# Matmuls without a reader in the start of the kernel, and another table of slots

## The chip, the cores and the metric

One core of one Trainium2 chip. The metric is the device time of one execution in microseconds; the kernel before took 924.21 us (median of 3 runs, 923.58 to 925.59).

## What is computed

A transformer layer on x of 8 batches x 512 tokens x 256 features. First a layer norm and differential attention, 16 heads of two score maps each (32 maps of 512 x 512, head size 8):

```
q, k = rope(ln(x) @ Wq.T), rope(ln(x) @ Wk.T); v = ln(x) @ Wv.T
attn = softmax(q1 k1 * s) v - lam * softmax(q2 k2 * s) v
x = x + (rms_norm(attn) * gamma * (1 - lambda_init)) @ Wo.T
```

Then a gated feed-forward with weights quantised to -s, 0, s:

```
x = x + (silu(ln(x) @ w1q.T) * (ln(x) @ w3q.T)) @ w2q.T
```

## The kernel before

A batch has 8 quads of 4 score maps, and a quad has 8 slots. In each slot TensorE computes two score tiles (read by VectorE, which takes the row maxima, L848), 18 slots ahead of two transposed score tiles (read by ScalarE, which takes the exponentials, L709). The products with v are added up over four of the eight slots of the next quad. The dense jobs (q and k of the next batch, output projection and feed-forward of the earlier ones) are strewn between these by the table `PLAN`, which names the slots of a batch (0 to 63) at which each job and each of its readers is put; every engine goes through the same slots in its fixed order, and the seven PSUM banks are dealt out from the same table. Ahead of slot 0 of the first batch come the scaling of the weights, q, k and v of that batch, and the lead: its first 18 slots of row maxima. `keep_busy` issues matmuls whose result nobody reads; before the change it is used only in the tail.

Of the kernel before, what the change touches and what calls it, by code (L numbers as in the profile page):

```python
# [29 lines left out]
B, T, E = 8, 512, 256  # L30
# [3 lines left out]
NT = T // P  # L34
# [3 lines left out]
NB = -(-HIDDEN // HB)  # L38
HPAD = HB * NB
QUADS = 2 * H // 4  # L40
SLOTS = 8
# [24 lines left out]
AHEAD = 18  # L66
# [4 lines left out]
Last = namedtuple("Last", "diff sq sum ms inside rms rms_in")  # L71

PLAN = {
    "OT": tuple(8 * k + 1 for k in range(QUADS)), "MT": tuple(8 * k + 2 for k in range(QUADS)),
    "out": tuple(8 * k + 2 for k in range(QUADS)), "max_rows": tuple(8 * k + 3 for k in range(QUADS)),
    "copy_o": tuple(8 * k + 7 for k in range(QUADS)),
    "X1T": (6, 8), "xh_high": (7, 9), "xh_low": (8, 10),
    "QK": (11, 13, 15, 19), "raw": (12, 14, 16, 20), "cast": (21, 21, 35, 35),
    "V": (29, 31), "v": (30, 32),
    "AT": (17, 18), "attn_high": (18, 19), "attn_low": (19, 20),  # L80
    "OP": (21, 23), "residual": (23, 25),
    "X2T": (30, 32), "x2_high": (31, 33), "x2_low": (32, 34),
    "A": (35, 39, 45, 49, 53, 59), "tanh": (36, 40, 46, 50, 54, 60), "gate_a": (37, 41, 47, 51, 55, 61),
    "B": (37, 43, 47, 51, 55, 61), "gate_b": (38, 44, 48, 52, 56, 62), "g_high": (38, 44, 48, 52, 56, 62),
    "g_low": (39, 45, 49, 53, 57, 63),
# [3 lines left out]
    "split": tuple(8 * k + 6 for k in range(QUADS)),  # L89
    "normalise": (3, 11, 19, 32, 38, 43, 51, 59),  # L90
    "rope": (14,) * 6 + (22,) * 4 + (31,) * 4 + (37,) * 2,
    "down_weights": (4, 7, 11),
}
LAST = {
# [14 lines left out]
def on(name, t, i):  # L109

    plan = LAST if i == B and name in LAST else PLAN
    return [n for n, slot in enumerate(plan[name]) if slot == t]


def _banks():

    free = [0.0] * 7
    tables = []
    for turn in range(5):
        bank, last = {}, turn == 4  # L120
        for t in range(8 * QUADS):
            items = [("S", (2 * (t + AHEAD) + j) % TILES, t + 1.0 + 0.4 * j) for j in range(2) if not last or 2 * (t + AHEAD) < TILES]
            items += [("ST", 2 * t + j, t + 0.9 + 0.4 * j) for j in range(2)]
            items += [(name, n, PLAN[READ[name]][n] + 0.5) for name, cat in CATEGORY.items() for n in on(name, t, 0)
                      if not last or cat != "pre"]
            for name, n, end in items:
                x = min(range(6 if last and t >= LAST_VALUES[0] - 3 else 7), key=lambda x: free[x])
                bank[name, n] = x
                free[x] = end
        free = [f - 8 * QUADS for f in free]  # L130
        tables.append(bank)
    after = {("OT", 0): 4, ("AT", 0): 5, ("OT", 1): 0, ("AT", 1): 4, ("OP", 0): 0, ("OP", 1): 1, ("X2T", 0): 2, ("X2T", 1): 4}
    after |= {("DN", n): (1, 2, 3, 5)[n] for n in range(NT)}
    after |= {(name, m): (2 * m + "AB".index(name)) % 3 for name in "AB" for m in range(NB)}
    return tables[3], tables[4], after, {("DN", n): 3 + n for n in range(NT)}


BANK, ENDING, AFTER, STORED = _banks()
SPARE = 6
PRE_USED = {("X1T", c): c for c in range(EC)} | {("QK", j): 2 + j for j in range(4)} | {("V", h): 6 + h for h in range(2)}  # L140
# [24 lines left out]
def build(nc, x, wqk, wv, wo, w1, w3, w2, rope, ident_in, pads, lam_in, gamma_in, out):  # L165
    with ExitStack() as ctx:
        def sb(name, shape, dt):
            return ctx.enter_context(nc.sbuf_tensor(name, shape, dt))
# [4 lines left out]
        def sem(name):  # L173
            return ctx.enter_context(nc.semaphore(name))
# [42 lines left out]
        raw = sb("raw", [P, 4, T], F32)  # L217
# [6 lines left out]
        max_rows = sb("max_rows", [MAX_ROWS, 2, P], F16)  # L224
# [59 lines left out]
        setup = sem("setup")  # L284
# [9 lines left out]
        vo_unit = sem("vo_unit")  # L294
        vo_split = sem("vo_split")
        xh_high = sem("xh_high")
        attn_high = sem("attn_high")
# [60 lines left out]
        def max_slot(m, j):  # L358

            return 2 * (1 - m % 2) + j  # L360
# [145 lines left out]
        def _(pe):  # L506
            last_on_bank = {}

            def take_bank(name, n, b):

                x = SPARE if name == "O" else bank_number(name, n, b)
                if x in last_on_bank:
                    used, value = released(*last_on_bank[x])
                    wait(pe, used, value)
                last_on_bank[x] = (name, n, b)
                return banks[x]

            def transposed_scores(b, q, m):
                if m == 0:
                    sem_q = shift_loaded[q % 2]  # L520
                    pe.wait_ge(sem_q, 128 * b + 32 * (q // 2) + 32)
                chunk, pair = m // 2, m % 2
                for j in range(2):
                    bank = take_bank("ST", 16 * q + 2 * m + j, b)
                    rows = slice(ROWS * (2 * pair + j), ROWS * (2 * pair + j) + ROWS)
                    pe.matmul(bank[:, :], k_stack[rows, q, chunk * P:chunk * P + P],  # L526
                              q_stack[rows, q, :], start=True, stop=True).then_inc(st_ready, 1)

            def scores(b, q, m):
                if m == 0:  # L530
                    pe.wait_ge(stack_loaded[q], 32 * b + 32)
                tile = m // 2
                for j in range(2):
                    bank = take_bank("S", 16 * q + 2 * m + j, b)
                    rows = slice(ROWS * max_slot(m, j), ROWS * max_slot(m, j) + ROWS)
                    pe.matmul(bank[:, :], q_stack[rows, q, tile * P:tile * P + P],  # L536
                              k_stack[rows, q, :], start=True, stop=True).then_inc(s_ready, 1)
# [96 lines left out]
            def keep_busy(n):  # L634

                for _ in range(n):
                    pe.matmul(o_bank[:, :], wqk_parts[:, 0, 0, 0, :], wqk_parts[:, 0, 0, :, :], start=True, stop=True)

            def iteration(i, att, pre, post, down):
                for t in range(8 * QUADS):  # L640
                    k, m = t // 8, t % 8
                    u = t + AHEAD
                    if u < 8 * QUADS and att:
                        scores(i, u // 8, u % 8)
                    if u >= 8 * QUADS and pre:
                        scores(i + 1, u // 8 - QUADS, u % 8)
                    if att:
                        transposed_scores(i, k, m)
                    if m in PV_SLOTS and (att if k else post and i < B):
                        values(*((i, k - 1) if k else (i - 1, QUADS - 1)), PV_SLOTS.index(m))  # L650
                    if i == B - 1 and t in LAST_VALUES:
                        values(B - 1, QUADS - 1, LAST_VALUES.index(t))
                    for name, cat in CATEGORY.items():
                        for n in on(name, t, i):
                            if runs(cat, name, n, att, pre, post, down):
                                b, q = job_batch(cat, name, n, i)
                                dense(name, q, b)
                                if (name, n, i) == ("OP", 1, B):
                                    keep_busy(14)
                                if (name, n, i) == ("X2T", 1, B):  # L660
                                    keep_busy(5)
                    if i == B and t == 0:
                        values(B - 1, QUADS - 1, NT - 1)
# [9 lines left out]
            for j in range(4):  # L673
                pe.wait_ge(qk_split, 2 if j < 2 else 4)
                dense("QK", j, 0)

            pe.wait_ge(wv_summed, 1)
            pe.matmul(o_bank[:, 3:4], ones[:, :], abs_sums[:, 3:4], start=True, stop=True).then_inc(scale_ready, 1)
            pe.wait_ge(vo_split, 2)
            for h in range(2):  # L680
                dense("V", h, 0)
            pe.wait_ge(abs_done, 5)
            pe.matmul(o_bank[:, 0:5], ones[:, :], abs_sums[:, 0:5], start=True, stop=True).then_inc(scale_ready, 1)
            for m in range(SLOTS):
                scores(0, 0, m)
            for m in range(3):
                scores(0, 1, m)
            dense("MT", 0, 0)
            for u in range(SLOTS + 3, AHEAD):
                scores(0, u // 8, u % 8)  # L690
            iteration(0, True, True, False, False)
            pe.wait_ge(vo_split, 4)
            pe.wait_ge(ternary, 7)
# [643 lines left out]
```

## Time and profile before

| | before |
|---|---|
| median of 3 runs | 924.21 us |
| the profiled execution, its time | 928.4 us |
| its span | 925.5 us |
| granted TensorE clock, mean | 0.957 |
| TensorE busy | 837.4 us, 90% |
| VectorE busy | 831.7 us, 90% |
| ScalarE busy | 716.9 us, 77% |
| GpSimd busy | 639.9 us, 69% |

The shares are means over the whole span. The kernel has a start (0 to about 61 us), eight batches of attention with the dense jobs between, and a tail, and each has a share of its own. The granted clock is a share of TensorE's full speed: 1.00 is 2.4 GHz, 0.50 is 1.2 GHz.

### The profile page before, as it was taken

The numbers are of one execution on the slowest core, as the hardware profiler recorded it, in microseconds if no ns is written. First come the engines' busy times: TensorE is split into PE (matmuls) and PEld (weight loads), VectorE is DVE, ScalarE is ACT, GpSimd is POOL, SyncE is SP. The second block draws the span as 40 slices with busy tenths as digits, with TensorE's granted clock in tenths as the row PEclk, the third lists the DMA queues.
The fourth block names the chain that finished last, engine by engine and source line by source line (L and its number), as shares of the span: only waits on it lengthen the run. The fifth ranks groups of instructions, "written<-read, shape, count | busy, mean of one in ns | idle before, by whom it ended". The sixth has DMA issues, their size and how long they took to land.

```text
span 925.5 us, 17781 instructions
## 1 busy us (share of the span) xinstructions
PE 837.4 (90%) x5979; PEld 304.7 (33%) x5979; DVE 831.7 (90%) x1551; ACT 716.9 (77%) x1379; POOL 639.9 (69%) x1230
## 2 busy tenths in 40 slices
PE   4459878999989999999989999899989999999998
PEld 2212322233333423333333433333323433333355
DVE  6897899998999999999999999999999999999455
ACT  2126888888978898788988898788978899888933
POOL 1298785688757886588857886588757886536733
PEclk9556999999999999999999999999999999999999
DMA  6400022101220121102220121101320120100010
GB/s 208 159 24 2 36 87 61 27 17 61 64 70 2 59 92 47 36 2 78 85 71 1 58 93 41 42 2 58 104 70 1 59 93 24 36 2 25 1 47 23
DMA packets 43500, 47.89 MB, mean 52 GB/s; under 512 B 5990, under 2 KB 35986, under 8 KB 43410
## 3 DMA queue, kind: packets, MB, share of 16 engines
q1 hardware_dynamic: 43410, 46.76, 16.0%
q8 instruction: 48, 0.79, 0.3%
q14 instruction: 42, 0.34, 0.1%
HBM read 29.45 MB, written 17.30 MB: 51 GB/s over the span
## 4 chain that ended last, share of the span: by engine, by line
PE 53%; DVE 25%; ACT 12%; issue 5%; POOL 3%; DMA 1%; SPq 1%; DVEq 0%; POOLq 0%
DVE row_max L848 15%; PE o_bank L550 13%; PE bank L536 9%; ACT probs L709 8%; PE bank L608 8%; PE bank L568 4%; PE bank L526 4%; PE bank L556 4%; PE bank L617 4%; PE bank L575 3%; DVE x1n L914 2%; DVE stats L867 2%; ACT x_res L773 2%; DVE o_scaled L862 1%; PE bank L595 1%
## 5 line engine op out<-in xcount | busy, mean ns | idle before, releaser
L848 DVE TENSOR_REDUCE row_max<-bank 128x1 f32<-128x512 f32 x1024 | 642.8, 681 | 46.7 <-PE bank L536 45.2
L709 ACT ACTIVATE probs<-bank 128x512 f32<-128x512 f32 x1024 | 559.9, 603 | 92.8 <-PE bank L526 82.2
L526 PE MATMUL bank<-q_stack,k_stack 32*128 32x512 f16 x1024 | 252.9, 394 | 27.9 <-DVE row_max L848 13.4
L550 PE MATMUL o_bank<-probs,v_sb 128*17 128x512 f32 x2016 | 271.1, 610 | 0.0
L536 PE MATMUL bank<-k_stack,q_stack 32*128 32x512 f16 x1024 | 215.9, 401 | 27.4 <-DVE row_max L848 22.6
L536 PEld LDWEIGHTS bank<-k_stack,q_stack 32*128 32x128 f16 x1024 | 51.1, 91 | 282.5 <-ACT probs L709 123.3
L1215 POOL TENSOR_TENSOR o_rms<-o_ms,minus_half 128x8 f32<-128x8 f32 x62 | 103.2, 1664 | 4.9
L608 PE MATMUL bank<-x2T,t 128*114 128x512 f16 x384 | 100.7, 389 | 2.7 <-DVE gate L906 0.2
L526 PEld LDWEIGHTS bank<-q_stack,k_stack 32*128 32x128 f16 x1024 | 63.3, 91 | 86.7 <-DVE row_max L848 38.7
L1230 POOL TENSOR_TENSOR gT<-x1n,gT 114x512 f16<-114x512 f32 x48 | 55.6, 1159 | 29.7 <-ACT gT L778 29.7
L1198 POOL TENSOR_TENSOR o_diff<-o_scaled 128x128 f32<-128x128 f32 x62 | 28.4, 458 | 47.1 <-DVE o_scaled L862 47.1
L608 PEld LDWEIGHTS bank<-x2T,t 128*114 128x114 f16 x384 | 43.2, 130 | 43.1 <-ACT probs L709 10.4
L550 PEld LDWEIGHTS o_bank<-probs,v_sb 128*17 128x17 f32 x2016 | 33.5, 95 | 58.6 <-issue 48.9
L568 PE MATMUL bank<-xhT,wqk_parts 128*128 128x512 f16 x192 | 47.7, 388 | 2.1 <-DVE xhT L880 2.1
L556 PE MATMUL bank<-ident,o_sb 128*128 128x128 f32 x256 | 43.7, 295 | 2.8 <-ACT o_sb L738 0.9
L1171 POOL TENSOR_TENSOR var_eps<-mean_var,eps 128x4 f32<-128x4 f32 x15 | 3.0, 203 | 60.3 <-DVE mean_var L876 60.3
L738 ACT ACTIVATE o_sb<-o_bank,o_scale 128x512 f32<-128x512 f32 x63 | 44.4, 704 | 0.0
L906 DVE SCALAR_TENSOR_TENSOR gate<-x_res,bank 114x512 f32<-114x512 f32 x48 | 32.5, 678 | 11.1 <-ACT x_res L773 11.1
L773 ACT ACTIVATE x_res<-bank,half 114x512 f32<-114x512 f32 x48 | 33.5, 699 | 10.3 <-PE bank L608 10.2
L617 PE MATMUL bank<-t,gT 114*128 114x256 f16 x336 | 41.2, 273 | 0.0
L747 ACT COPY max_rows<-bank 32x128 f16<-32x128 f16 x64 | 16.2, 253 | 30.7 <-PE bank L582 30.4
L914 DVE SCALAR_TENSOR_TENSOR x1n<-gate,bank 114x512 f32<-114x512 f32 x48 | 32.6, 679 | 6.0 <-PE bank L608 5.4
(154 smaller groups left out, 996.4 us busy)
## 6 DMA issues: line engine op xcount, KB each, us to landing
q_stack<-stack_q SPq DMA_DIRECT2D x64, 128.0 KB, 2.2
k_stack<-stack_k SPq DMA_DIRECT2D x64, 128.0 KB, 2.3
x_pre<-in_x SPq DMA_DIRECT2D x8, 512.0 KB, 4.0
stack_q<-parts SPq DMA_DIRECT2D x8, 512.0 KB, 2.8
stack_k<-parts SPq DMA_DIRECT2D x8, 512.0 KB, 3.2
x_res<-in_x SPq DMA_DIRECT2D x8, 512.0 KB, 4.0
out<-x SPq DMA_DIRECT2D x7, 512.0 KB, 2.9
stack_q<-parts SPq DMA_DIRECT2D x8, 256.0 KB, 3.4
```

Source lines behind the costliest of these rows:

```text
L526: pe.matmul(bank[:, :], k_stack[rows, q, chunk * P:chunk * P + P], q_stack[rows, q, :], start=True, stop=True).then_inc(st_ready, 1)
L536: pe.matmul(bank[:, :], q_stack[rows, q, tile * P:tile * P + P], k_stack[rows, q, :], start=True, stop=True).then_inc(s_ready, 1)
L550: mm = pe.matmul(sums[32 * slot:32 * slot + VD + 1, :], v_sb[:, b % 2, c, head, :], probs[:, q % 2, c, slot, :], start=(c == 0), stop=(c = ...
L556: t = pe.transpose(d[:, n * P:n * P + P], src(n), idn)
L568: mm = pe.matmul(d[:, :], wqk_parts[:, w, c, n, :], xhT[:, a, c, :], start=(c == 0 and (w, a) == PASSES[0]), stop=(c == EC - 1 and (w, a) ...
L608: mm = pe.matmul(d[0:HB, :], t13[:, "AB".index(name), c, n * HB:n * HB + HB], x2T[:, part, c, :], start=(c == 0 and part == 0), stop=(c == ...
L617: mm = pe.matmul(d[:, 0:E], gT[:, part, m, n * P:n * P + P], t2[:, m, :], start=(m == 0 and part == 0), stop=(m == NB - 1 and part == 1))
L709: act.activation(probs[:, q % 2, chunk, 2 * pair + j, :], job_bank("ST", 16 * q + n, b)[:, :], ACT.Exp, scale=exp_unit).then_inc(exp_done, 1)
L773: act.activation(th[:, m % 2, :], job_bank("A", m, b)[0:HB, :], ACT.Tanh, scale=half[0:HB, 0:1]).then_inc(tanh_done, 1)
L848: dve.tensor_reduce(row_max[:, q % 2, m // 2, max_slot(m, j):max_slot(m, j) + 1], job_bank("S", 16 * q + 2 * m + j, b)[:, :], AX.X, ALU.ma ...
L1215: pool.tensor_tensor(o_rms[:, :], o_ms[:, :], minus_half[:, :], ALU.pow).then_inc(o_step, 1)
L1230: pool.tensor_tensor(gT[:, 1, m, :], g[:, m % 2, :], gT[:, 0, m, :], ALU.subtract).then_inc(glo_done, 1)
```

## The change

Six calls of `keep_busy` are added on TensorE: 36 matmuls behind q and k of the first batch, 6 in front of its v, 13 behind the second slot of the lead, 3 in every further slot of the lead, and 3 in each of the first 8 slots of the first batch. Each writes `o_bank`, 128 x 512, from a weight tile. The new waits keep them from writing while VectorE reads `o_bank`. The table of slots has other numbers for most jobs, and the banks ahead of and behind the steady batches are dealt out anew to suit it.

```python
def keep_busy(n):
    for _ in range(n):
        pe.matmul(o_bank[:, :], wqk_parts[:, 0, 0, 0, :], wqk_parts[:, 0, 0, :, :], start=True, stop=True)
```

```diff
--- before.py
+++ after.py
@@ -71,24 +71,45 @@
 Last = namedtuple("Last", "diff sq sum ms inside rms rms_in")
 
 PLAN = {
-    "OT": tuple(8 * k + 1 for k in range(QUADS)), "MT": tuple(8 * k + 2 for k in range(QUADS)),
-    "out": tuple(8 * k + 2 for k in range(QUADS)), "max_rows": tuple(8 * k + 3 for k in range(QUADS)),
-    "copy_o": tuple(8 * k + 7 for k in range(QUADS)),
-    "X1T": (6, 8), "xh_high": (7, 9), "xh_low": (8, 10),
-    "QK": (11, 13, 15, 19), "raw": (12, 14, 16, 20), "cast": (21, 21, 35, 35),
-    "V": (29, 31), "v": (30, 32),
-    "AT": (17, 18), "attn_high": (18, 19), "attn_low": (19, 20),
-    "OP": (21, 23), "residual": (23, 25),
-    "X2T": (30, 32), "x2_high": (31, 33), "x2_low": (32, 34),
-    "A": (35, 39, 45, 49, 53, 59), "tanh": (36, 40, 46, 50, 54, 60), "gate_a": (37, 41, 47, 51, 55, 61),
-    "B": (37, 43, 47, 51, 55, 61), "gate_b": (38, 44, 48, 52, 56, 62), "g_high": (38, 44, 48, 52, 56, 62),
+    "OT": (1, 9, 17, 25, 33, 41, 49, 56),
+    "MT": (2, 9, 18, 27, 34, 42, 50, 59),
+    "out": (2, 10, 18, 26, 35, 42, 50, 58),
+    "max_rows": (3, 12, 19, 28, 35, 43, 51, 59),
+    "copy_o": (7, 15, 23, 32, 39, 47, 55, 63),
+    "X1T": (5, 9),
+    "xh_high": (6, 10),
+    "xh_low": (7, 11),
+    "QK": (11, 13, 15, 19),
+    "raw": (12, 14, 16, 20),
+    "cast": (21, 22, 35, 36),
+    "V": (26, 31),
+    "v": (27, 34),
+    "AT": (17, 18),
+    "attn_high": (19, 19),
+    "attn_low": (19, 20),
+    "OP": (21, 23),
+    "residual": (23, 25),
+    "X2T": (30, 30),
+    "x2_high": (31, 31),
+    "x2_low": (32, 32),
+    "A": (35, 39, 45, 49, 53, 55),
+    "tanh": (36, 40, 46, 50, 54, 56),
+    "gate_a": (37, 41, 47, 51, 55, 57),
+    "B": (37, 43, 47, 51, 55, 61),
+    "gate_b": (38, 44, 48, 52, 56, 62),
+    "g_high": (38, 44, 48, 53, 57, 62),
     "g_low": (39, 45, 49, 53, 57, 63),
-    "DN": (3, 5, 7, 27), "finish": (5, 7, 9, 29),
-    "stats1": (0, 0, 1, 1), "mean1": (2,), "norm1": (3,),
-    "stats2": (24, 24, 26, 26), "mean2": (27,), "norm2": (27,),
-    "split": tuple(8 * k + 6 for k in range(QUADS)),
+    "DN": (1, 5, 7, 25),
+    "finish": (3, 7, 11, 27),
+    "stats1": (0, 0, 1, 1),
+    "mean1": (1,),
+    "norm1": (3,),
+    "stats2": (25, 25, 26, 26),
+    "mean2": (27,),
+    "norm2": (27,),
+    "split": (5, 13, 22, 29, 38, 47, 51, 60),
     "normalise": (3, 11, 19, 32, 38, 43, 51, 59),
-    "rope": (14,) * 6 + (22,) * 4 + (31,) * 4 + (37,) * 2,
+    "rope": (16, 16, 16, 16, 16, 16, 26, 26, 26, 26, 32, 32, 32, 32, 37, 37),
     "down_weights": (4, 7, 11),
 }
 LAST = {
@@ -129,10 +150,10 @@
                 free[x] = end
         free = [f - 8 * QUADS for f in free]
         tables.append(bank)
-    after = {("OT", 0): 4, ("AT", 0): 5, ("OT", 1): 0, ("AT", 1): 4, ("OP", 0): 0, ("OP", 1): 1, ("X2T", 0): 2, ("X2T", 1): 4}
-    after |= {("DN", n): (1, 2, 3, 5)[n] for n in range(NT)}
-    after |= {(name, m): (2 * m + "AB".index(name)) % 3 for name in "AB" for m in range(NB)}
-    return tables[3], tables[4], after, {("DN", n): 3 + n for n in range(NT)}
+    after = {("OT", 0): 1, ("AT", 0): 5, ("OT", 1): 2, ("AT", 1): 1, ("OP", 0): 2, ("OP", 1): 3, ("X2T", 0): 4, ("X2T", 1): 1}
+    after |= {("DN", n): (3, 4, 0, 5)[n] for n in range(NT)}
+    after |= {(name, m): 2 + (2 * m + "AB".index(name)) % 3 for name in "AB" for m in range(NB)}
+    return tables[3], tables[4], after, {("DN", n): (0, 1, 5, 6)[n] for n in range(NT)}
 
 
 BANK, ENDING, AFTER, STORED = _banks()
@@ -646,6 +667,8 @@
                         scores(i + 1, u // 8 - QUADS, u % 8)
                     if att:
                         transposed_scores(i, k, m)
+                    if i == 0 and k == 0:
+                        keep_busy(3)
                     if m in PV_SLOTS and (att if k else post and i < B):
                         values(*((i, k - 1) if k else (i - 1, QUADS - 1)), PV_SLOTS.index(m))
                     if i == B - 1 and t in LAST_VALUES:
@@ -674,20 +697,26 @@
                 pe.wait_ge(qk_split, 2 if j < 2 else 4)
                 dense("QK", j, 0)
 
+            keep_busy(36)
             pe.wait_ge(wv_summed, 1)
             pe.matmul(o_bank[:, 3:4], ones[:, :], abs_sums[:, 3:4], start=True, stop=True).then_inc(scale_ready, 1)
+            pe.wait_ge(vo_unit, 1)
+            keep_busy(6)
             pe.wait_ge(vo_split, 2)
             for h in range(2):
                 dense("V", h, 0)
             pe.wait_ge(abs_done, 5)
             pe.matmul(o_bank[:, 0:5], ones[:, :], abs_sums[:, 0:5], start=True, stop=True).then_inc(scale_ready, 1)
-            for m in range(SLOTS):
+            for m in range(2):
                 scores(0, 0, m)
-            for m in range(3):
-                scores(0, 1, m)
-            dense("MT", 0, 0)
-            for u in range(SLOTS + 3, AHEAD):
+            pe.wait_ge(setup, 1)
+            pe.wait_ge(vo_unit, 3)
+            keep_busy(13)
+            for u in range(2, AHEAD):
                 scores(0, u // 8, u % 8)
+                if u == SLOTS + 2:
+                    dense("MT", 0, 0)
+                keep_busy(3)
             iteration(0, True, True, False, False)
             pe.wait_ge(vo_split, 4)
             pe.wait_ge(ternary, 7)
```

## Rows read from the trace of the kernel before

**Rows 1.** Windows: stretch, then busy us (x instructions) by engine, clock, DMA share, GB/s.

```profile
20.00:30.00 10.00, 0.81 (x5) 0.25 (x2) 9.93 (x18) 2.86 (x5) 0.00 (x0) 0.68 0.27 100
30.00:40.00 10.00, 6.15 (x32) 4.32 (x32) 6.76 (x24) 1.56 (x3) 0.03 (x1) 0.63 0.70 225
...
70.00:80.00 10.00, 9.35 (x40) 2.61 (x41) 7.33 (x13) 6.73 (x13) 9.48 (x10) 0.50 0.00 0
80.00:90.00 10.00, 10.00 (x60) 2.48 (x53) 6.31 (x11) 6.33 (x14) 6.25 (x7) 0.75 0.01 2
...
380.00:480.00 100.00, 95.21 (x711) 34.83 (x707) 95.47 (x173) 85.70 (x166) 75.89 (x150) 0.99 0.17 54
```

**Rows 2.** Timeline of TensorE: start us, length us, then line, tiles, count and idle before.

```profile
15.31 5.34 PE L568 MATMUL bank<-xhT,wqk_parts 128*128 128x512 f16 x24 [2.09 <-DVE xhT L880]
...
32.19 5.27 PE L575 MATMUL bank<-wv_parts,xhT 128*128 128x256 f16 x24 [1.76 <-DVE wv_parts L1032]
```

**Rows 3.** Timeline of VectorE, the wait behind the first v.

```profile
37.62 0.16 DVE L1108 TENSOR_SCALAR unscale<-o_bank 128x1 f32<-128x1 f32 x1 [2.87 <-PE o_bank L683]
```

## The prediction

> In the steady batches TensorE and VectorE bound each other: in 380 to 480 us they are busy 95.21 and 95.47 us at a clock of 0.99, so no filler can help there and none is put there. The start is another matter. TensorE stands nearly still in 20 to 30 us, the clock falls to 0.68, 0.63 and then 0.50, and it comes back only between 80 and 90 us [rows 1]. From 70 to 90 us TensorE is busy 19.35 of 20 us at half clock, and VectorE idles 2.67 + 3.69 = 6.4 us [rows 1].
>
> The fillers should hold the clock up. One matmul of this size took 5.34 / 24 = 0.22 us at full clock [rows 2], so the 36 behind q and k fill some 8 us in which TensorE has nothing to do. If the clock then stays at full, three things follow. The first v takes 5.27 us for 24 matmuls of half the width [rows 2]; at full clock it takes about half, 2.6 us, and VectorE's wait of 2.87 us behind it [rows 3] nearly goes: minus 2.5 us. The lead stays bound by VectorE's row maxima, so nothing there. Of the 6.4 us of 70 to 90 us I count 5.5 us. That is 8 us.
>
> The new table of slots acts in every batch, but VectorE idles only 4.5 us in 100 there [rows 1]; about 1/3 us won per batch is 2.5 us. The fillers cost nothing as long as the clock is up: three of them and two score matmuls are 1.1 us a slot, under the 1.2 us of its two row maxima. The sum is 924.2 - 8 - 2.5 = 913.7 us.
>
> The strongest way to the other side: the fillers fail to hold the clock, so that each costs 0.44 us on TensorE's queue in the lead and the first quad, some 70 of them up to 20 us of which most lies behind VectorE's pace, and the new table loses 1 us per batch; then the time is about 936 us.
>
> I predict 913.7 us, with a range of 905 to 920 us; chances 0.9 for faster by over 0.2%, 0.04 for within 0.2%, 0.06 for slower by over 0.2%.

## The result and the profile after

The change took 919.90 us (median of 11 runs, 916.08 to 923.73) against 924.21 us: a ratio of 0.9954, 95% interval 0.9938 to 0.9969. It is faster by about 4.3 us, where 10.5 us were forecast. Measured a second time, beside other runs of the kernel before, the ratio was 0.9946 (0.9923 to 0.9969). The ratios here and below are taken over all fast runs (one run of the kernel before, of 1397 us, is not among them), so that they are not exactly the quotients of the medians beside them.

| | before | after |
|---|---|---|
| median | 924.21 us | 919.90 us |
| profiled execution | 928.4 us | 917.72 us |
| its span | 925.5 us | 915.9 us |
| granted clock, mean | 0.957 | 0.992 |
| TensorE busy | 837.4 us | 851.8 us |
| VectorE busy | 831.7 us | 830.6 us |

The two traces differ by 9.6 us, the medians by 4.3 us. The profile of before stands for a long run of its kernel, that of after for a short one.

The same stretches after as in [rows 1], from the windows of the trace (stretch, busy us by engine, clock, DMA share, GB/s):

```profile
20.00:30.00 10.00, 10.00 (x46) 4.47 (x45) 9.21 (x16) 3.93 (x7) 0.00 (x0) 0.95 0.21 79
30.00:40.00 10.00, 8.47 (x56) 5.01 (x54) 9.00 (x28) 1.36 (x3) 1.80 (x1) 1.00 0.65 212
70.00:80.00 10.00, 9.32 (x64) 3.13 (x62) 9.33 (x16) 8.19 (x17) 9.48 (x10) 1.00 0.00 0
80.00:90.00 10.00, 9.75 (x71) 3.01 (x71) 8.25 (x14) 8.92 (x18) 9.00 (x10) 1.00 0.02 4
380.00:480.00 100.00, 96.09 (x716) 35.48 (x714) 96.47 (x179) 85.00 (x167) 75.53 (x150) 1.00 0.17 54
```

The clock is up in 70 to 90 us, and VectorE idles 2.4 us there in place of 6.4 us. In 380 to 480 us VectorE is busy 1.0 us more: the batches go by faster. TensorE's timeline after, in the places of [rows 2], and the first fillers:

```profile
14.96 8.28 PE L589 MATMUL bank<-xhT,wqk_parts 128*128 128x512 f16 x24 [2.72 <-DVE xhT L909]
23.08 7.93 PE L658 MATMUL o_bank<-wqk_parts 128*128 128x512 f16 x36
...
32.89 2.79 PE L596 MATMUL bank<-wv_parts,xhT 128*128 128x256 f16 x24
```

And VectorE's wait of [rows 3] after:

```profile
35.84 0.16 DVE L1137 TENSOR_SCALAR unscale<-o_bank 128x1 f32<-128x1 f32 x1 [0.40 <-PE o_bank L709]
```

The 36 fillers took 7.93 us, v fell from 5.27 to 2.79 us, and the wait behind it from 2.87 to 0.40 us, all as forecast. That the 24 matmuls of q and k took 8.28 us here and 5.34 us before has nothing to do with the fillers, which come behind them: the granted clock was 0.51 in 14 to 21 us of this trace and 1.00 in that one, and the six other traces, the second one of the kernel before among them, have 6.85 to 7.03 us. But then VectorE's timeline in the lead (the first line runs up to the stand, the others behind it):

```profile
40.69 10.86 DVE L877 TENSOR_REDUCE row_max<-bank 128x1 f32<-128x512 f32 x18 [0.20 <-PE bank L557]
53.84 1.29 DVE L877 TENSOR_REDUCE row_max<-bank 128x1 f32<-128x512 f32 x2 [2.29 <-PE bank L557]
55.56 7.27 DVE L877 TENSOR_REDUCE row_max<-bank 128x1 f32<-128x512 f32 x12 [0.43 <-PE bank L557]
```

The lead began its row maxima 1.8 us earlier (38.02 against 39.79 us) and ended 0.9 us later (62.83 against 61.93 us). A batch has 128 exponentials, so the start of every 128th one divides the eight traces into batches. Batch 7 is counted up to its last exponential. From the traces' times, in us ("MT later" and "rope" are the third and the fifth experiment):

```
                   before  before  fillers   table  change  change      MT    rope
                            again    alone   alone           again   later
start of batch 0    61.49   60.60    59.23   61.35   62.20   66.03   58.72   61.16
batch 0 takes      100.20   96.30    94.06  100.48   98.76  100.75   99.85   96.86
batch 1 takes      104.90  104.69   103.09  104.07  102.21  102.23  104.34  102.18
batches 2 to 6     524.55  523.10   523.92  517.54  517.68  517.53  517.53  517.43
batch 7 takes       95.84   95.84    95.86   99.25   96.54   96.53   99.17   96.52
behind it            38.5    38.5     38.5    38.9    38.5    38.5    38.5    38.5
span                925.5   919.1    914.7   921.6   915.9   921.6   918.2   912.7
```

### The profile page after: what moved, and what is told of

Same layout as the page of the kernel before. It is cut to its first block, busy times and chain, and to the rows that moved or that the text cites. A ratio compares the mean times of both kernels' runs of the same rounds, so it can differ in the third digit from the quotient of the medians.

```text
span 915.9 us, 18036 instructions
## 1 busy us (share of the span) xinstructions
PE 851.8 (93%) x6106; PEld 315.5 (34%) x6106; DVE 830.6 (91%) x1551; ACT 706.6 (77%) x1379; POOL 636.6 (70%) x1230
## 4 chain that ended last, share of the span: by engine, by line
PE 55%; DVE 19%; ACT 16%; issue 4%; DMA 3%; POOL 2%; SPq 1%; DVEq 0%; POOLq 0%
PE o_bank L571 16%; DVE row_max L877 12%; ACT probs L738 10%; PE bank L557 9%; PE bank L629 7%; PE bank L547 5%; PE bank L589 5%; PE bank L577 4%; PE bank L616 2%; PE bank L638 2%; DVE stats L896 1%; ACT o_sb L767 1%; PE o_bank L658 1%; PE bank L596 1%; ACT x_res L802 1%
## 5 line engine op out<-in xcount | busy, mean ns | idle before, releaser
L571 PE MATMUL o_bank<-probs,v_sb 128*17 128x512 f32 x2016 | 266.1, 600 | 1.4 <-ACT o_sb L767 1.4
L547 PE MATMUL bank<-q_stack,k_stack 32*128 32x512 f16 x1024 | 235.3, 385 | 22.0 <-ACT probs L738 11.6
L557 PE MATMUL bank<-k_stack,q_stack 32*128 32x512 f16 x1024 | 209.1, 385 | 16.6 <-DVE row_max L877 5.3
L1216 POOL TENSOR_SCALAR max_scaled<-row_max 128x16 f32<-128x16 f32 x64 | 16.9, 264 | 65.8 <-DVE row_max L877 61.4
L658 PE MATMUL o_bank<-wqk_parts 128*128 128x512 f16 x146 | 37.8, 391 | 0.3 <-DVE unscale L1118 0.3
```

What stands on the lines that cost most here:

```text
L571: mm = pe.matmul(sums[32 * slot:32 * slot + VD + 1, :], v_sb[:, b % 2, c, head, :], probs[:, q % 2, c, slot, :], start=(c == 0), stop=(c = ...
```

## The experiments

### The fillers with the table of slots of before

```diff
 PLAN = {
-    "OT": (1, 9, 17, 25, 33, 41, 49, 56),
...
+    "OT": tuple(8 * k + 1 for k in range(QUADS)), "MT": tuple(8 * k + 2 for k in range(QUADS)),
...
```

The banks ahead of and behind the steady batches are those of before as well.

> The fillers of the change with the table of slots of before. Theory A (the start gives about 3 us, which the two traces show by quad 2 of the first batch, and the table gives the rest): 2 to 4 us faster than before, about 921. Rival B (the table gives nothing at the median, the fillers give the whole of the 4.3 us): 4 to 5.5 us faster, about 919.5. In its trace the batches from the second on take 105 us as before under both.

Measured: 918.37 us median, against 923.03 us for the kernel before beside it, a ratio of 0.9958 (0.9941 to 0.9976). The fillers alone give as much as the whole change, within the intervals. That falls to Rival B, and against Theory A. Batches 2 to 6 took 104.5 to 105.1 us each, as before; batch 1 took 103.09 us, 1.6 us less than in the second trace of before. TensorE at the first transposition of the row maxima in this trace (timeline):

```profile
48.83 0.39 PE L536 MATMUL bank<-k_stack,q_stack 32*128 32x512 f16 x2
50.08 0.22 PE L582 MATMUL bank<-identh,max_parts 128*32 128x128 f16 x1 [0.86 <-DVE row_max L856]
50.23 0.82 PE L637 MATMUL o_bank<-wqk_parts 128*128 128x512 f16 x3
```

The lead keeps the full clock (three fillers take 0.82 us), and batch 0 starts at 59.23 us. The 0.86 us are a wait for GpSimd, although the row names VectorE: GpSimd finished the input of the transposition at 49.94 us, 0.14 us ahead of it.

### The table of slots without the fillers in the start

```diff
-            keep_busy(36)
...
-            keep_busy(6)
...
-            for m in range(2):
+            for m in range(SLOTS):
                 scores(0, 0, m)
...
-            keep_busy(13)
...
-                keep_busy(3)
```

> The table of slots of the change without its fillers in the start. Theory A: the batches 2 to 6 take 103.5 us in place of 105, and the time is 1 to 2 us under before at the least, up to 8 us if the batches run as in the trace of the change. Rival B: within 1 us of before.

Measured: 922.19 us against 923.03 us, a ratio of 0.9986 (0.9968 to 1.0004): no change that can be told from zero, as Rival B said, though batches 2 to 6 take 517.5 us in its trace, as in the change; that half of Theory A was right. Beside the second trace of before, the five batches won 5.6 us; batch 0 took 4.2 us more and batch 7 3.4 us more. In the lead TensorE stands in front of the first transposition of the row maxima, and VectorE 0.91 us behind it (0.44 us with the table of before):

```profile
52.44 0.29 PE L603 MATMUL bank<-identh,max_parts 128*32 128x128 f16 x1 [2.97 <-DVE row_max L869]
```

The windows of this trace in batch 7 show the clock down:

```profile
820.00:830.00 10.00, 8.49 (x61) 2.90 (x56) 9.40 (x23) 5.80 (x13) 3.58 (x7) 0.90 0.16 53
830.00:840.00 10.00, 9.07 (x49) 3.32 (x53) 6.89 (x13) 6.97 (x15) 5.67 (x16) 0.76 0.01 3
```

### The first transposition of the row maxima three slots later in the lead

```diff
-                if u == SLOTS + 2:
+                if u == SLOTS + 5:
                     dense("MT", 0, 0)
```

> The change, with the first transposition of the row maxima (which waits for GpSimd) three slots later in the lead. Theory A (the lead lost the 2.5 us won at v because TensorE stands behind this wait, so that VectorE runs dry for 2.3 us and the clock falls for one stretch): VectorE's idle stretch in the lead goes, slot 0 comes about 2 us earlier, 1 to 2 us faster than the change. Rival C (the lead is bound by GpSimd's own chain or the fillers' time on TensorE): VectorE's idle time only moves to another slot, time as the change.

Measured: 918.74 us against 923.03 us, a ratio of 0.9944 (0.9922 to 0.9965), as the change. The trace shows what the edit was to do. TensorE's timeline:

```profile
52.83 0.23 PE L603 MATMUL bank<-identh,max_parts 128*32 128x128 f16 x1 [0.21 <-DVE row_max L877]
52.99 0.82 PE L658 MATMUL o_bank<-wqk_parts 128*128 128x512 f16 x3
```

VectorE's stand is gone, and batch 0 starts at 58.72 us, 3.5 us ahead of the first trace of the change; 0.9 us of that is an earlier start of the lead (37.16 against 38.02 us), the rest is somewhat over the 2 us that Theory A expected. But the clock was 0.83 in 60 to 70 us and fell again near 98, 132, 163 and 825 us, and batches 0, 1 and 7 took 1.1, 2.1 and 2.6 us more than in that trace. So the stand costs what was expected where it stands, and the median does not show the gain; within these intervals a gain of 1 us would not be seen either. That the transposition waits for GpSimd is half of the matter: in the change TensorE was free at 49.47 us, GpSimd had the input ready at 50.69 us, and the transposition ran at 51.60 us. For the last 0.9 us it waited for VectorE to read a score tile (next run).

### The change once more

No edit.

> The change itself once more, for a second trace beside the same runs of before. Theory A: 4 to 5 us faster than before at the median; where the time is above 920 the clock falls in some of the steady batches, and those batches take over 103.6 us. Rival: the batches take 103.5 us in each run and the spread comes from the start.

Measured: 920.58 us against 923.03 us, 0.9946 (0.9923 to 0.9969). The medians are only 2.5 us apart because the 11 runs fall in two groups, five of 914.8 to 916.6 us and six of 920.6 to 923.7 us, and the median is the lowest of the upper group. The steady batches are the same to 0.2 us in both traces of the change, and the 5.7 us between them lie ahead of batch 1: the rival is right on where the spread comes from. TensorE in the lead of this trace:

```profile
48.69 0.39 PE L557 MATMUL bank<-k_stack,q_stack 32*128 32x512 f16 x2
51.20 0.29 PE L603 MATMUL bank<-identh,max_parts 128*32 128x128 f16 x1 [2.13 <-DVE row_max L877]
51.42 1.46 PE L658 MATMUL o_bank<-wqk_parts 128*128 128x512 f16 x3
52.81 0.61 PE L557 MATMUL bank<-k_stack,q_stack 32*128 32x512 f16 x2
53.35 1.46 PE L658 MATMUL o_bank<-wqk_parts 128*128 128x512 f16 x3
```

And VectorE:

```profile
53.45 1.29 DVE L877 TENSOR_REDUCE row_max<-bank 128x1 f32<-128x512 f32 x2 [2.31 <-PE bank L557]
55.39 1.29 DVE L877 TENSOR_REDUCE row_max<-bank 128x1 f32<-128x512 f32 x2 [0.64 <-PE bank L557]
57.32 1.29 DVE L877 TENSOR_REDUCE row_max<-bank 128x1 f32<-128x512 f32 x2 [0.64 <-PE bank L557]
59.25 1.29 DVE L877 TENSOR_REDUCE row_max<-bank 128x1 f32<-128x512 f32 x2 [0.64 <-PE bank L557]
```

The new table deals the transposition bank 5, the bank of the score tile just ahead of it; the table of before deals it bank 1, which none of the ten tiles ahead has. So TensorE stands 2.13 us until VectorE has read its last tile at 51.15 us (GpSimd's part was ready at 50.02 us, so the bank costs 1.2 us of the stand and GpSimd the rest), VectorE then has nothing to read, and the clock is half when TensorE goes on: 0.52 in 51 to 65 us. A slot of three fillers and two scores starts every 1.93 us, where VectorE needs 1.29 us: 0.64 us are lost in each.

### The rotation of the first batch in the slots of before

```diff
+ROPE_FIRST = (14,) * 6 + (22,) * 4 + (31,) * 4 + (37,) * 2
...
     plan = LAST if i == B and name in LAST else PLAN
+    if i == 0 and name == "rope":
+        return [n for n, slot in enumerate(ROPE_FIRST) if slot == t]
```

> The change, with GpSimd's 16 rotation steps in the slots of the table of before, in the first batch alone. Theory D (in the first batch, where the slots are short, the later rotation makes q and k of the next batch late, TensorE stands 1.6 us for the stack and 1.6 us for the row maxima behind it in the queue, and the clock falls once more): both stands go below 1 us, quad 5 of the first batch takes 11 to 11.7 us in place of 12.7, and the time is 1 to 2 us under the change. Rival E (the loss in the first batch comes from the other jobs of the table and their banks): quad 5 stays above 12.4 us and the time is that of the change within 0.5 us.

Measured: 918.31 us against 923.17 us, a ratio of 0.9947 (0.9920 to 0.9974). The sixth quad of batch 0 (quad 5, counted from 0) took 10.88 us where the change took 12.85 and 12.73 us, so the mechanism is shown. A gain of 1 to 2 us at the median is neither shown nor excluded. The lead is that of the change, with the same stand of 2.13 us, but the clock fell only at the second group of fillers behind it:

```profile
50.74 0.23 PE L606 MATMUL bank<-identh,max_parts 128*32 128x128 f16 x1 [2.13 <-DVE row_max L880]
50.90 0.82 PE L661 MATMUL o_bank<-wqk_parts 128*128 128x512 f16 x3
51.65 0.39 PE L560 MATMUL bank<-k_stack,q_stack 32*128 32x512 f16 x2
51.97 1.23 PE L661 MATMUL o_bank<-wqk_parts 128*128 128x512 f16 x3
```

VectorE idled 1.39 us there, and batch 0 began at 61.16 us. TensorE's timeline of the change in the sixth quad, where it waits for the stack (the copies of q and k of the next batch that a DMA brings) and for the row maxima that the DMA queue carries behind it:

```profile
133.08 0.39 PE L557 MATMUL bank<-k_stack,q_stack 32*128 32x512 f16 x2 [1.59 <-DMA k_stack<-stack_k]
...
136.94 0.59 PE L547 MATMUL bank<-q_stack,k_stack 32*128 32x512 f16 x2 [1.63 <-DMA q_stack<-max_rows]
137.45 1.91 PE L571 MATMUL o_bank<-probs,v_sb 128*17 128x512 f32 x8
```

The same with the old rotation slots:

```profile
131.89 0.39 PE L560 MATMUL bank<-k_stack,q_stack 32*128 32x512 f16 x2 [0.29 <-DMA k_stack<-stack_k]
...
135.28 0.39 PE L550 MATMUL bank<-q_stack,k_stack 32*128 32x512 f16 x2 [0.73 <-DMA q_stack<-max_rows]
135.60 1.05 PE L574 MATMUL o_bank<-probs,v_sb 128*17 128x512 f32 x8
```

Eight value matmuls take 1.91 us behind the two stands and 1.05 us behind the shorter ones: the granted clock in 136 to 140 us was 0.62 in the change and 1.00 here, so the stands cost the clock as well.

### The kernel before once more

No edit.

> The kernel before once more, for a second trace. Theory F (the profile that the prediction was read from is 4 us above a usual run because the clock fell there in the first batch at 140 us and at the start of four steady batches): this trace has a span of 920 to 922 us, with fewer of these stretches, quads 5 and 6 of the first batch under 11 us, and batches 2 to 6 at 104.7 us or less. Rival G (its steady batches or its tail are slower in themselves): the stretches are there as before, and the difference lies elsewhere.

Measured: 921.27 us, span 919.1 us, a little under what the theory said, and a mean clock of 0.965. Windows of this trace:

```profile
60.00:70.00 10.00, 8.39 (x28) 2.10 (x29) 10.00 (x23) 7.36 (x14) 8.35 (x13) 0.50 0.01 2
70.00:80.00 10.00, 9.06 (x47) 2.65 (x47) 7.33 (x13) 6.65 (x14) 9.48 (x10) 0.67 0.00 0
80.00:90.00 10.00, 9.93 (x72) 2.93 (x70) 8.59 (x14) 9.22 (x19) 8.89 (x10) 1.00 0.02 4
130.00:145.00 15.00, 12.91 (x99) 3.20 (x91) 14.69 (x26) 12.96 (x26) 11.62 (x31) 1.00 0.30 87
```

The last stretch in the first trace of before (its 80 to 90 us stand in [rows 1]):

```profile
130.00:145.00 15.00, 11.85 (x86) 2.97 (x78) 13.00 (x23) 11.28 (x23) 10.67 (x28) 0.89 0.29 89
```

The kernel gets its full clock back without fillers too, here some 8 us sooner: VectorE idles 4.1 us in 70 to 90 us, not 6.4. It falls no more at 140 us, and the sixth and seventh quads take 10.71 and 10.72 us. Of the 6.4 us between the two traces of before, 4.8 us lie ahead of batch 1. On the steady batches the theory held in part: of the four low stretches at their starts two stayed, and batches 2 to 6 are 1.5 us shorter in all.

## Why the prediction was right in its direction and wrong in its size

**The result and its main cause.** The change is faster by 0.46% (0.31 to 0.62%), about 4.3 us, where 10.5 us were forecast. (A filler is a matmul whose result nobody reads. A batch has 8 quads of 8 slots; the lead is the 18 slots of row maxima that are computed ahead of batch 0, the first batch.) The fillers keep TensorE's granted clock up in the start: 0.95 and 1.00 in 20 to 40 us where it was 0.68 and 0.63, and 1.00 in 70 to 90 us where it was 0.50 and 0.75. With the fillers alone and the old table of slots the kernel took 918.37 us against 923.03 us, a ratio of 0.9958; with the new table alone it took 922.19 us, 0.9986, with an interval that holds 1. So the gain is worth no more than the fillers' own. Three steps of the forecast failed: its term for 70 to 90 us was read from an unusually long run, it put the lead at nothing, and it gave the table a gain in each batch and no loss at the edges. The new table wins in the middle and loses about as much at the edges, and the two parts meet in the lead, where the table takes away what the fillers had won there.

**Right: what the fillers do.** It was forecast that 36 of them fill 8 us (7.93 us measured), that the v of the first batch goes from 5.27 us to about 2.6 us (2.79), that VectorE's wait behind it nearly goes (2.87 to 0.40 us), and that a slot of the lead takes 1.1 us of TensorE's time at full clock (1.08 us, under VectorE's 1.21 us). Against the profile that the forecast was read from, the trace with the fillers alone starts batch 0 2.3 us sooner and is 6.1 us shorter over that batch: 8.4 us, where 8 were forecast. That the sum is so near is in part luck. The first two quads gave 4.4 us where 5.5 were counted, and 1.7 us came from the sixth and seventh quads, where the clock had fallen near 140 us in that one trace of before; the forecast had not counted them.

**Wrong: the size of the gain at 70 to 90 us.** The forecast took 5.5 us from an idle time of 6.4 us of VectorE in that stretch, without a reason for that share. The 6.4 us were those of one execution, and a long one: its span was 925.5 us, while 23 later runs of the same kernel had 918.4 to 924.4 us, with 921.2 us in the middle. The warning was in the page of the profile, with 928.4 us for the profiled execution beside a median of 924.21 us, and the forecast did not use it. In a second trace of the kernel before (span 919.1 us) the clock came back some 8 us sooner by itself, and the second quad of the first batch took 14.66 us instead of 17.50 us; with fillers it takes 13.2 us. So the quad gave 1.4 us beside that run and 4.3 us beside the long one; the second trace is a short one of its kernel, and the usual size lies between. Against the second trace the fillers alone are worth 3.6 us up to the second batch and 1.6 us in it, which goes with the 4.7 us between the medians (3.9 us by the ratio). The 1.6 us are the fourth quad of the second batch: 15.88 us in both traces of before, where the clock fell in it, and 14.30 us with fillers. With the new table alone it took 14.20 us, so both parts of the change take away the same 1.6 us; why the clock stays up there is open.

**Wrong: "the lead stays bound by VectorE's row maxima, so nothing there".** In the two traces of the change, batch 0 started at 62.20 and 66.03 us, behind the 61.49 and 60.60 us of the kernel before, in spite of an earlier start of the lead; with the fillers and the old table it started at 59.23 us. The new table deals the first transposition of the row maxima the bank of the score tile just ahead of it, so that it has to wait until VectorE has read that tile. TensorE stood 2.13 us there, where it stood 0.86 us (for GpSimd's part of the input) with the old table. With the three fillers of the slot still ahead of the next scores, VectorE then idled 2.3 us, and the clock fell. It idled 1.39 us in a run with the same stand where the clock held for one slot more, and 0.91 us with the new table and no fillers. At half clock three fillers and two scores take 1.93 us a slot, more than the 1.29 us of two row maxima. The forecast had named fillers at half clock as the way to the other side, for a clock that never rose; they did it in a small part of the start. (Its price for that side was too low: it counted some 70 fillers in the lead and the first quad and up to 20 us of TensorE's time, but 85 are put there, and at its own 0.44 us each they are 37 us.) With the transposition three slots later VectorE's stand was gone and batch 0 started at 58.72 us, but the median, 918.74 us, was that of the change within its interval: in its trace the clock fell later in that batch and in two others instead. So this loss is shown where it arises, and not at the median.

**Wrong: the table, too small in the middle and with no edges.** The forecast gave it 1/3 us a batch, 2.5 us in all. Batches 2 to 6 took 517.4 to 517.7 us in five traces with the new table against 523.1 to 524.6 us in three with the old one, so 1.1 us a batch or more. But the first batch got longer, 98.8 and 100.8 us in the two traces of the change, against 94.1 us with the fillers and the old table, and the last by 0.7 us (3.4 us where the clock fell in it). One cause in the first batch is shown: it is shorter than a steady one (94.1 us against some 104.8 us with the old table and fillers) and has as many slots, so that the later slots of the rotation of q and k, which GpSimd does, made them late for the next batch. TensorE waited 1.59 us for their stack and 1.63 us for the row maxima behind it in the DMA queue. With the rotation back in its old slots in that batch alone, the waits were 0.29 and 0.73 us and the quad took 10.88 us in place of 12.85 us; the batch was 1.9 us shorter. The kernel took 918.31 us against 923.17 us for the kernel before, 0.9947 where the change had 0.9954 and 0.9946, so that a gain of that size over the change is inside the interval and not shown. What the first batch loses besides (the fourth quad took 12.75 and 13.84 us, but 12.06 to 12.86 us with the old table; the first quad too is longer) and what the last loses in its fourth quad (14.50 us against 13.56 us) was not traced to one job.

**Sum, beside the second trace of the kernel before.** The first trace of the change (915.9 us) has +1.6 us up to batch 0, +2.5 us in batch 0, -2.5 us in batch 1, -5.4 us in batches 2 to 6 and +0.7 us in batch 7, in all -3.1 us, as the spans differ. Beside that trace all of what the fillers had won ahead of batch 1 is given back, and the change lives on the later batches. By the ratios over all runs the two parts simply add up: fillers alone -0.42%, table alone -0.14%, both -0.46% and -0.54%, each within about 0.2%. The traces show losses in the lead that only the two together have, but they are one or two executions of each kernel, and the ratios neither show nor exclude such a loss. How the 4.3 us divide between the two parts is not settled more finely than that, nor was it tried which of the six groups of fillers are needed.

**The spread.** The two traces of the change are 5.7 us apart, all of it ahead of batch 1, and every one of the steady batches agrees within 0.2 us. Its runs fell in two groups: spans of 913.0 to 915.9 us at mean clocks of 0.990 to 0.994, and 917.8 to 921.6 us at 0.983 to 0.989. After the same stand of 2.13 us the clock was 0.62 in 52 to 56 us and full from 56 us on in one trace, and 0.52 in 51 to 65 us in the other. The Trainium skill, in "TensorE: Matmul & The Clock Gate", section "What's actually happening", says that the window over which the hardware watches TensorE's activity is free-running and does not reset when a kernel starts, and that the moment of a transition varies for this reason. The traces agree that the moment varies; that this is the reason for these 5.7 us is argued and not shown.

## What to carry to other kernels

Hold the profiled execution's time against the median before reading a gain from its idle times: the idle time from which 5.5 us were counted here came from a run 4 us above the median, and the quad in which most of it lay won 4.3 us beside that run and 1.4 us beside a short one. The stretches of low clock are what changes most between runs. Fillers pay where TensorE would stand idle anyway; behind a wait on their path (here for GpSimd and then a PSUM bank, 2.13 us) they came out at half clock and lengthened the queue that they were to speed up. A table of slots made for the steady batches has to be looked at in the first and the last batch too, where the slots are shorter and the rotation and its DMAs have less time for the same number of slots.

## What the runs showed that was not expected

The steady state repeats itself to a few hundredths of a microsecond: each of batches 2 to 5 took 103.52 to 103.55 us in four of the five traces with the new table, and in the fifth three took 103.55 us and one 103.70 us. What varied lay ahead of batch 2, at the starts of batches under the old table, and in one quad of batch 7.

A stretch of low clock goes with very different losses. At the start of a steady batch of the kernel before (clock 0.89 in 260 to 275 us) the quad took 14.15 us in place of 13.61 us. In the last batch under the new table the fourth quad took 17.08 us with a stretch about twice as long (clock 0.79 in 820 to 836 us) and 14.50 us without. How much of that is the length and how much the place, and whether the low clock or a wait ahead of it came first, was not separated.
